# Two graph layers on eight cores: the first stage and the attention in one program block, query blocks of 256 with two key tiles in a score bank

## The edit

The first and the second program block become one. The engines run `first_sync`, `first_gpsimd` and so on, which hold the old first block's instructions, and go on with the attention without a meeting of all engines. The tiles of both are laid out so that `mq`, `mk`, `mk_end` and `warm` exist beside those of the first stage; they are cleared by GpSimd early, where the dead rows of `mk` used to be filled by DMA. The bias rows are loaded before the first stage has ended, the planes leave from four buffers instead of two, and the keys and queries of group 0 are loaded as soon as the first two of four parts are stored. All query blocks are 256 wide (13 for a group), and a job has two key tiles beside each other in its 512 columns of S; each has its own matmul. GpSimd's negation of the queries is two instructions for each block instead of seven.

```diff
-    WB = 512
-    WIDTHS = ((XT,) + (WB,) * 6, (WB,) * 6 + (XT,))
-    NBL = len(WIDTHS[0])
+    QB = XT
+    WB = 2 * QB
+    NBL = NP // QB
+    JB = NT // 2
...
-            STEPS = NG * NBL * NT * 4
-            JOBS = NG * NBL * NT
+            STEPS = NG * NBL * JB * 4
+            JOBS = NG * NBL * JB
...
+                wait(sp, s_deg, NT)
+                for gi in range(3):
+                    max_bias(sp, 0, gi)
+                for t in range(2):
+                    max_bias_end(sp, 0, t)
...
+                for tile in (*mk, mk_end, *mq, warm):
+                    pool.memset(tile[:], 0.0).then_inc(s_mz, 1)
...
+                        wait(sp, s_mz, 8)
+                        for t in range(NW // 2):
+                            wait(sp, s_oqk[t], 32)
+                        max_keys(sp, 0, 0)
+                        max_queries(sp, 0, 0, 0)
+                        max_keys_end(sp, 0)
+                        for t in range(NW // 2, NW):
+                            store_planes(sp, t)
+                        max_keys(sp, 0, 1)
+                        max_queries(sp, 0, 1, 1)
                         max_keys(sp, 0, 2)
-                        extra_loads(sp)
+                        for t in range(NW):
+                            store_values(sp, t)
                         for u in range(LEAD):
                             max_loads(sp, u)
+                            if u == 8:
...
+                                extra_loads(sp)
...
-                        def negate(n, piece):
-                            rg, a = divmod(piece + 1, 4)
-                            rows = q_blk[n % 2][64 * rg + 32:64 * rg + 56, a, 0:width(n)]
+                        def negate(n):
                             wait(pool, s_qp[n % 2], 128 * (n // 2 + 1))
-                            nc.gpsimd.tensor_scalar(rows, rows, -1.0, None, ALU.mult).then_inc(s_qn, 1)
-                            wait(pool, s_qn, 7 * (n - 1) + piece + 3)
...
+                            for rg in range(2):
+                                rows = q_blk[n % 2][64 * rg + 32:64 * rg + 56, 1 - rg:GH // 2, :]
+                                nc.gpsimd.tensor_scalar(rows, rows, -1.0, None, ALU.mult).then_inc(s_qn, 1)
+                            wait(pool, s_qn, 2 * n + 2)
...
                         for u in range(UNITS):
+                            n, late = divmod(u - LEAD, 4 * JB)
+                            if n >= 0 and late == 20 and n + 1 < NG * NBL:
+                                negate(n + 1)
...
-                            nc.scalar.activation(prob[born(j, d // 4) % QR][:, d % 4, 0:w], S[b][:, 0:w], ACT.Exp, scale=2.0).then_inc(s_e[b], 1)
+                            nc.scalar.activation(prob[born(j, d // 4) % QR][:, d % 4, :], S[b][:], ACT.Exp, scale=2.0).then_inc(s_e[b], 1)
...
-                            nc.tensor.matmul(S[b][:, 0:w], k_res[base:base + KR, d // 2, s * P:(s + 1) * P], q_blk[n % 2][base:base + KR, d // 2, 0:w],
-                                             start=False, stop=True, skip_group_check=True).then_inc(s_s[b], 1)
+                            for t in range(2):
+                                done = nc.tensor.matmul(S[b][:, t * QB:(t + 1) * QB], k_res[base:base + KR, d // 2, (2 * s + t) * P:(2 * s + t + 1) * P],
+                                                        q_blk[n % 2][base:base + KR, d // 2, :], start=False, stop=True, skip_group_check=True)
+                            done.then_inc(s_s[b], 1)
...
-                            cols = slice(w // 4 * r, w // 4 * (r + count))
+                            t = r // 2
                             for d in range(4):
-                                done = nc.tensor.matmul(O[32 * d:32 * d + 32, cols], v_pad[:, s, 4 * q + d, :], prob[born(j, q) % QR][:, d, cols],
+                                done = nc.tensor.matmul(O[32 * d:32 * d + 32, 0:QB], v_pad[:, 2 * s + t, 4 * q + d, :], prob[born(j, q) % QR][:, d, t * QB:(t + 1) * QB],
                                                         start=first, stop=True, skip_group_check=True)
```

More of the change, by code:

```diff
@@ L118, in open_ @@
                     lambda n: ctx.enter_context(nc.semaphore(n)))
-        with ExitStack() as c1:
-            sb, pb, sem = open_(c1)
+        with ExitStack() as shared:
+            sb, pb, sem = open_(shared)
             G = CORES
@@ L125, in graph_layers_kernel @@
             GW = H * PLACES
[L126 to L136, removed]
@@ L148, in graph_layers_kernel @@
[L148 to L158, removed]
@@ L159, in graph_layers_kernel @@
[L159 to L167, removed]
@@ L403, in graph_layers_kernel @@
-        with ExitStack() as shared:
-            sb, pb, sem = open_(shared)
             mq = [sb(f"mq{i}", [P, GH, 2 * P], fp16) for i in range(3)]
@@ L407, in graph_layers_kernel @@
             mk_end = sb("mk_end", [P, GH, LC], fp16)
-            adj_row = [sb(f"adj_row{i}", [P, 2 * XC], fp32) for i in range(3)]
             adj_end = [sb(f"adj_end{i}", [P, LC], fp32) for i in range(2)]
@@ L415, in graph_layers_kernel @@
             warm = sb("warm", [P, XC], fp16)
+            layer = ExitStack()
+            lsb, lpb, _ = open_(layer)
+            row = [lsb(f"row{i}", [P, NP], fp32) for i in range(RB)]
+            xs = lsb("xs", [P, NT, F], fp32)
+            hn = lsb("hn", [P, NT, F], fp32)
+            w0s = lsb("w0s", [F, F], fp32)
+            eye = lsb("ident", [P, P], fp32)
+            ones = lsb("ones", [P, P], fp32)
+            stats = lsb("stats", [P, NT, 6], fp32)
+            mv = lsb("mv", [P, NT, 2], fp32)
+            rstd = lsb("rstd", [P, NT], fp32)
+            expo = lsb("expo", [P, NT], fp32)
+            deg = lsb("deg", [P, NT], fp32)
+            dis = lsb("dis", [P, NT], fp32)
+            h_scale = lsb("h_scale", [P, NT], fp32)
+            h_bias = lsb("h_bias", [P, NT], fp32)
+            own = lsb("own", [P, WIN], fp32)
+            aggs = lsb("aggs", [F, WIN], fp32)
+            upd_s = lsb("upd_s", [P, NW, F], fp32)
+            h2 = lsb("h2", [P, NW, F], fp32)
+            hT = lsb("hT", [F, WIN + 1], fp32)
+            h_part = [lsb(f"h_part{i}", [F, WIN], fp32) for i in range(2)]
+            w_sum = lsb("w_sum", [P, 2], fp32)
+            power = lsb("power", [P, 4], fp32)
+            base = lsb("base", [P, 4], fp32)
+            scales = lsb("scales", [P, 2], fp32)
+            lsb("gap", [P, 512], fp32)
+            wT = lsb("wT", [F, 3, G, GW], fp32)
+            mask = lsb("mask", [P, 2, G], fp32)
+            planes = ExitStack()
+            psb = open_(planes)[0]
+            adj_win = psb("adj_win", [P, NT, WIN], fp32)
+            h_sel = adj_win[:, 0:G, :]
+            w_sq = psb("w_sq", [F, G * GW], fp32)
+            planes.close()
+            lsb("h_kept", [P, G, WIN], fp32)
+            qk_parts = [lsb(f"qk_parts{i}", [P, 2, 2, H, P], fp16) for i in range(NW)]
+            v_out = [lsb(f"v_out{i}", [P, H * P], fp32) for i in range(NW)]
+            agg = lpb("agg", [P, 512], fp32)
+            turned = lpb("turned", [P, 512], fp32)
+            small = lpb("small", [P, 512], fp32)
+            pj = [lpb(f"pj{i}", [P, 512], fp32) for i in range(5)]
+            NB = len(pj)
+            layer.close()
+            adj_row = [sb(f"adj_row{i}", [P, 2 * XC], fp32) for i in range(3)]
             swept = [sb(f"swept{i}", [P, 2, XC], fp16) for i in range(2)]
@@ L418, in graph_layers_kernel @@
             X = [pb(f"X{i}", [P, 2, 512], fp32) for i in range(2)]
+            s_zero, s_eye, s_cst = sem("s_zero"), sem("s_eye"), sem("s_cst")
+            s_in, s_w, s_w0, s_msk = sem("s_in"), sem("s_w"), sem("s_w0"), sem("s_mask")
+            s_ld = [sem(f"s_ld{i}") for i in range(RB)]
+            s_at, s_ac = sem("s_at"), sem("s_ac")
+            s_c, s_lnv, s_rstd = sem("s_c"), sem("s_lnv"), sem("s_rstd")
+            s_deg, s_dp, s_dis, s_hs, s_hb, s_h = sem("s_deg"), sem("s_dp"), sem("s_dis"), sem("s_hs"), sem("s_hb"), sem("s_h")
@@ new lines, in graph_layers_kernel @@
+            s_ws, s_wm, s_wb, s_wp, s_wc = sem("s_ws"), sem("s_wm"), sem("s_wb"), sem("s_wp"), sem("s_wc")
+            s_ht = sem("s_ht")
+            s_ag, s_agc, s_u, s_res, s_var, s_rs2 = sem("s_ag"), sem("s_agc"), sem("s_u"), sem("s_res"), sem("s_var"), sem("s_rs2")
+            s_h2, s_h2t, s_htc, s_part, s_sel, s_pj = sem("s_h2"), sem("s_h2t"), sem("s_htc"), sem("s_part"), sem("s_sel"), sem("s_pj")
+            s_hi, s_lo, s_vo = sem("s_hi"), sem("s_lo"), sem("s_vo")
+            s_oqk = [sem(f"s_oqk{i}") for i in range(NW)]
@@ new lines, in graph_layers_kernel, with first_sync @@
+            s_ov = sem("s_ov")
+            s_sp = sem("s_sp")
+            s_mz = sem("s_mz")
+            TURN_BANKS = [(w, a, min(4, NT - a)) for w in range(NW) for a in range(0, NT, 4)]
+            def first_sync(sp):
+                sp.dma_start(xs[:], x_own.rearrange("(t p) f -> p t f", p=P)).then_inc(s_in, 16)
+                for t in range(NT):
```

(162 more changed lines are left out.)

461 lines of the change are left out of this document (139 added, 322 removed).

## The program it belongs to

```python
# layer 0
h = relu(layernorm(x))
adj_hat = adj + eye(n)
d = (adj_hat.sum(1) + 1e-8) ** -0.5
x = x + relu((d[:, None] * adj_hat * d[None, :]) @ h @ weight)
# layer 1
h = relu(layernorm(x))
q, k, v = ((h @ W.T).reshape(d, n, 8) for W in (Wq, Wk, Wv))   # d = 128 heads
a = softmax(einsum('dnh,dmh->dnm', q, k) * d ** -0.5 + adj + adj, axis=2)
x = x + einsum('dnm,dmh->dnh', a, v).reshape(n, 8 * d) @ Wo.T
```

## The kernel as it stood

| | before |
|---|---|
| time, median of 3 runs | 2047.89 us (2047.6 to 2048.77) |
| the profiled execution's own time, and its span on the slowest core | 2054.29 us, 2052.5 us |
| spans of the 8 cores | 2039.3 to 2052.5 us |
| busy PE, DVE, ACT, POOL | 1853.8, 1765.0, 1676.2, 1219.6 us |
| 600 to 1800 us: busy share | DVE 98%, ACT 98%, POOL 72%, granted TensorE clock 1.00 |
| 165 to 215 us | PE 25.0 us, DVE 24.0 us, ACT 16.5 us, POOL 0.0 us busy |
| 215 to 330 us | PE 64.0 us, DVE 87.8 us, ACT 11.1 us, POOL 75.1 us busy, granted clock 0.57 |
| 1900 to 2000 us | PE 97.9 us, ACT 91.5 us, DVE 16.6 us busy, granted clock 0.81 |

### One profiled run, no edit

The page is one execution under the profiler, slowest core; times in us unless marked ns, Lnnn a source line. Parts: engine busy times, 40 slices in busy tenths (PEclk is TensorE's granted clock), DMA queues, the critical chain, the costliest instruction groups (busy, mean ns, idle before and its releaser), DMA issues. The chain is left out here.

```text
span 2052.5 us, 46705 instructions; the slowest of 8 cores (2039.3 to 2052.5 us)
## 1 busy us (share of the span) xinstructions
PE 1853.8 (90%) x18065; PEld 557.6 (27%) x18065; DVE 1765.0 (86%) x2912; ACT 1676.2 (82%) x3368; POOL 1219.6 (59%) x1889
## 2 busy tenths in 40 slices
PE   3445259999999999999999999999999999999997
PEld 3113013332222222222222222222222222222234
DVE  5775578999999999999999999999999999994113
ACT  3113003669999999999999999999999999999985
POOL 2220755777768677676766767677686776764000
PEclk9557559999999999999999999999999999998888
DMA  9984855534443343434454675344433434332211
GB/s 309 338 282 103 133 104 95 118 112 114 123 121 114 115 123 111 128 116 124 126 136 119 150 144 142 111 122 121 126 114 114 125 106 128 113 118 58 76 48 34
DMA packets 201878, 262.14 MB, mean 128 GB/s; under 512 B 95076, under 2 KB 133405, under 8 KB 198071
## 3 DMA queue, kind: packets, MB, share of 16 engines
q1 hardware_dynamic: 200669, 256.53, 46.2%
q10 hardware_dynamic: 986, 2.63, 0.6%
HBM read 250.83 MB, written 8.25 MB: 126 GB/s over the span
## 5 line engine op out<-in xcount | busy, mean ns | idle before, releaser
L1042 ACT ACTIVATE prob<-S 128x512 f32<-128x512 f32 (+1 forms) x2912 | 1436.6, 564 | 73.5 <-PE S L1123 54.5
L608 DVE CUSTOM_DVE_ANT_0 swept<-X,adj_row 128x1024 f16<-128x1024 f32 x1248 | 1460.8, 1220 | 41.6 <-PE X L638 23.3
L1143 PE MATMUL O<-prob,v_pad 128*32 128x256 f32 (+1 forms) x11648 | 897.4, 381 | 8.4 <-ACT o_sb L1070 8.4
L1123 PE MATMUL S<-q_blk,k_res 60*128 60x512 f16 (+1 forms) x2912 | 881.6, 372 | 2.6
L638 PE MATMUL X<-mk,mq 40*128 40x512 f16 x2496 | 753.7, 392 | 66.5 <-DMA mq<-q_planes 33.7
L567 POOL TENSOR_TENSOR sums<-sums 128x512 f32<-128x512 f32 (+4 forms) x520 | 316.3, 608 | 342.3 <-DVE sums L605 309.5
L569 POOL TENSOR_SCALAR sums<-sums 128x512 f32<-128x512 f32 (+4 forms) x520 | 364.4, 701 | 45.5
L1143 PEld LDWEIGHTS O<-prob,v_pad 128*32 128x32 f32 x11648 | 230.7, 108 | 485.1 <-issue 419.7
L572 POOL TENSOR_TENSOR sums<-sums 128x512 f32<-128x512 f32 (+3 forms) x416 | 289.2, 695 | 34.8
L638 PEld LDWEIGHTS X<-mk,mq 40*128 40x128 f16 x2496 | 148.0, 94 | 565.6 <-DVE m_part L608 352.8
L1123 PEld LDWEIGHTS S<-q_blk,k_res 60*128 60x128 f16 x2912 | 208.7, 93 | 180.5 <-ACT prob L1042 109.0
(11 more groups left out here) (106 smaller groups left out, 451.9 us busy)
## 6 DMA issues: line engine op xcount, KB each, us to landing
adj_row<-in_adj SPq DMA_DIRECT2D x156, 512.0 KB, 3.9
adj_key<-in_adj_keys SPq DMA_DIRECT2D x312, 256.0 KB, 3.6
row<-in_adj_own SPq DMA_DIRECT2D x26, 1664.0 KB, 11.5
adj_end<-in_adj SPq DMA_DIRECT2D x52, 128.0 KB, 2.1
adj_key<-in_adj_keys SPq DMA_DIRECT2D x52, 128.0 KB, 2.8
mq<-q_planes SPq DMA_DIRECT2D x52, 64.0 KB
mk<-k_planes SPq DMA_DIRECT2D x18, 128.0 KB
q_blk<-q_planes SPq DMA_DIRECT2D x36, 64.0 KB
```

The costliest lines, as they stand in the source:

```text
L608: nc.vector.tensor_tensor_reduce(out=swept[u % 2][:], in0=X[u % 2][:], in1=adj_row[gi % 3][:].rearrange("p (a b) -> p a b", a=2), scale=1. ...
L1042: nc.scalar.activation(prob[born(j, d // 4) % QR][:, d % 4, 0:w], S[b][:, 0:w], ACT.Exp, scale=2.0).then_inc(s_e[b], 1)
L1123: nc.tensor.matmul(S[b][:, 0:w], k_res[base:base + KR, d // 2, s * P:(s + 1) * P], q_blk[n % 2][base:base + KR, d // 2, 0:w], start=False, ...
L1143: done = nc.tensor.matmul(O[32 * d:32 * d + 32, cols], v_pad[:, s, 4 * q + d, :], prob[born(j, q) % QR][:, d, cols], start=first, stop=Tru ...
```

## Forecast, written ahead of the run

The prediction took ScalarE and VectorE together to bound the steady stretch, with room on TensorE. It summed 2048 - 75 (tail) - 28 (between stages) + 7 (stalls for O) + 11 (weight loads) = 1963 us, range 1935 to 2005 us.

## Measured

Run time went down by 1.6%.

| | before | after |
|---|---|---|
| time, median | 2048.33 us (2047.6 to 2048.91, 4 runs) | 2019.62 us (2011.15 to 2027.63, 4 runs) |
| ratio to before | 1 | 0.984, 95% interval 0.9801 to 0.9879 |
| spans of the 8 cores, profiled execution | 2039.3 to 2052.5 us | 1999.8 to 2025.8 us |
| exponentials, score matmuls | 2,912, 2,912 | 2,704, 5,408 |

The kernel became faster by 29 us; 85 us were forecast, and 2019.6 us lies outside the range of 1935 to 2005 us. The four times after fall into two pairs, 2011 and 2013 us, 2026 and 2028 us: in the profiled execution (2027.63 us) cores 6 and 7, and later cores 4 and 5, were granted a TensorE clock of 0.81 for 160 to 162 us in a stretch where it costs. Stage by stage I therefore compare core 0, which was never granted 0.81 in the profiles here; its span went from 2041.8 to 1999.8 us, 42 us less.

What follows compares the result with a forecast made beforehand.

Steps and rivals of the forecast that it cites:

- The first 104: Narrow 256-wide steps at the start of the attention: VectorE paced them anyway, so making them full costs nothing.
- The tail, 75 us: After the last unit, 104 narrow steps disappear and 84 full ones stay; about 75 us saved of 78 us of ScalarE.
- The start, 28 us from the seam between the first stage and the attention: Between the stages, GpSimd idle 55 us and TensorE waiting 33.7 us for mq; early loads and clearing return 28 us.
- The doubled weight loads, 11 us: Two extra 93 ns loads a step mostly disappear in TensorE's waits; 0.7% of 1,284 steps charged, 11 us.
- the rival of a slower kernel, 2191 us: TensorE is in truth full, both added loads exposed, 239 us, giving 2191 us; chance of slower by over 0.2%: 0.04.
- More query blocks, 7 us for stalls at the copy of O: 26 instead of 14 query blocks bring 12 more stalls for O of 0.6 us each, 7 us.

## Review

### Why the prediction was wrong

The kernel got faster because 104 half-empty steps left the tail (72 us on core 0) and the first sweep came 32 us earlier. That it got faster by 29 us and not by 85 goes back mainly to one step of the forecast. Of the 104 steps at the start of the attention, which were 256 columns wide and became 512 wide, it said: "The first 104 were paced by VectorE anyway, so full ones cost nothing there." That step failed. On core 0 that stretch (units 67 to 172) took 124.4 us before and 163.3 us after, 39 us more, which is over half of what the shorter tail gave. The forecast took it that VectorE would go on setting the pace, as in the later stretch with full steps. But here the kernel also issues filler matmuls, whose result nobody reads, to keep TensorE's clock up, one or two in each unit; I counted neither them nor what full steps leave free.

- **The fillers, 20 us.** With 256-wide steps a unit with its filler took 1.155 us, paced by VectorE. With full steps TensorE needs 1.434 us for the same unit, 0.33 us of it the filler, and paces both others. With the 95 single fillers of steps 14 to 109 left out, these units took 1.198 us each, the stretch 142.9 us instead of 163.3, and the kernel 1991.4 us instead of 2019.6. On core 0 the span fell by 23 us (1999.8 to 1976.5). That the medians differ by more, 28 us, fits the clock of 0.81 (below), but no run separates the two.
- **A fall of the clock, 12 us.** At the start of the full steps a small store waited 6.9 us among key loads that had been moved ahead of it; TensorE idled 5.5 us, and the granted clock went from 1.00 to 0.50 (2.4 to 1.2 GHz) for 20 us. With these loads four steps later, as in the kernel before, ScalarE waited 1.3 us for the store, the clock stayed at 1.00, and the stretch took 150.9 us instead of 163.3. The change had moved the loads (from steps 4 and 8 to 0 and 4, in lines of the diff that are not among those printed), and the forecast has no term for it.
- The rest of the 39 us, 163.3 - 20.4 - 12.4 - 124.4 = 6 us, is about what 105 units at 1.20 instead of 1.155 us cost (5 us). That is arithmetic on two separate runs; fillers and loads were not changed together.

The other steps:

- **The tail, 75 us: near.** 104 narrow steps after the last sweep disappear; the tail went from 153.7 to 81.7 us, 72 us. The 78 us behind the forecast were read on a core at a clock of 0.81; on core 0 the same 208 exponentials took 73.8 us. The full steps left there are 74 (147 exponentials) and not 84, but before as well as after, so the difference stands.
- **The start, 28 us from the seam between the first stage and the attention: mis-sized.** The first sweep came 32 us earlier, more than forecast, but the 68 leading units took 113.2 instead of 102.1 us, so 21 us were left. With the merge alone the kernel took 2036.5 us, 14 us less than the 2050.5 us of the kernel before that ran beside it. In the leading units of the new kernel VectorE waited 19.6 us for a bias row (10.2 before), and TensorE 15.6 us for the rows of adj that 128 queries of one more head need (3.3 before). That these are the loads queued behind the stores of v I infer from the order of the queue; no run tried it.
- **The doubled weight loads, 11 us and the rival of a slower kernel, 2191 us.** They cost next to nothing: with two matmuls for each score tile in the kernel before and nothing else changed, it took 2053.3 us, ratio 1.0013 (0.9989 to 1.0038), and from unit 172 on 3 us more on core 0. The term was too large, and the rival, with both loads exposed, had them at 239 us.
- **More query blocks, 7 us for stalls at the copy of O: too large.** TensorE's wait for that copy grew from 8.4 to 10.3 us, 2 us. The pace of the steady stretch went from 1.195 to 1.200 us a unit, 5.5 us in all, against the 7 + 11 us of both terms.
- **The change to the second group of heads, 4 us: no term.** Units 700 to 790 took 114.2 instead of 110.2 us on core 0. With the merge alone they took 110.2 us, with the new query blocks alone 117.3 us, so this comes with the query blocks. No run tried which load or wait it is.
- **The clock of 0.81 in the steady stretch: not foreseen.** Before, the 164 us that two cores spent at that clock fell into the tail, which lasted 161.8 us on core 6 against 153.7 us on core 0. After, it met the sweeps of core 6 from 433 us on. There full steps with a filler took 1.67 us (units 143 to 177) and full steps without one 1.30 us (units 200 to 250), against 1.434 and 1.198 us at 1.00: at 0.81 a full step is slower even without the filler. This is part of why the medians differ by 29 us and core 0's spans by 42.

The Trainium skill says in "Perfetto Trace Analysis", section "Identifying the Most-Contended Engine", that the busy share of matmuls is not a good measure of how close TensorE is to its limit, as they are pipelined. The traces agree: from 390 to 450 us on core 0 TensorE was busy for 59.64 us in the kernel before, with VectorE setting the pace, and for 59.99 us in the new one, where it was itself the limit. What told them apart was who waited: VectorE was busy for 60.00 against 51.55 us, and TensorE's weight loads for the fillers waited 11.2 us for VectorE before and not at all after.

### What to carry to other kernels

Work that is only there to keep an engine's clock up is free only while that engine has room: when a change fills the steps around it, price it again, stage by stage. Take a stage's pace from that stage, with everything that is issued in it. Look also for small transfers that gate an engine, and at which large loads a change puts in front of them: 5.5 us of waiting cost 12 us here, as the clock fell with it.

### What the runs showed of the hardware

In a wait of TensorE of 5.5 us the granted clock fell from 1.00 to 0.50. On core 0 it came back after 20.5 and 23.9 us in two runs that issue two fillers a unit there, and after 23.9 us in the run without any. The clock fell with shorter pauses too: where the new kernel changes to the second group of heads, the clock of core 0 fell at 1210.2 us and came back 3.4 us later, though no single pause of TensorE there was over 0.8 us (busy TensorE, granted clock, DMA share, GB/s):

```profile
1205.00:1210.00 5.00, 3.98 (x46) 1.00 0.99 333
1210.00:1215.00 5.00, 4.37 (x40) 0.66 0.94 322
```

The Trainium skill describes in "TensorE: Matmul & The Clock Gate", Part 1, a clock that is halved by default and released by activity. The fall agrees: in the new kernel TensorE was busy for 1.59 and 2.86 us in the slices from 310 to 315 and 315 to 320 us, and the clock went to 0.59 in the second and 0.50 behind it. The return is slower than that sounds: from 320 to 335 us TensorE was recorded as busy for all of 15 us and the clock stayed at 0.50. What released it then is not shown.

The long stretches at a clock of 0.81 lasted 160 to 164 us. This is the slowest core of the new kernel, core 6 (window, its length, then busy time and instructions of PE, PEld, DVE, ACT and POOL, granted clock, DMA share, GB/s):

```profile
350.00:430.00 80.00, 79.99 (x832) 31.13 (x829) 66.73 (x108) 65.89 (x123) 46.90 (x70) 1.00 0.36 98
433.00:593.00 160.00, 159.44 (x1633) 59.14 (x1631) 138.87 (x220) 135.52 (x256) 96.71 (x142) 0.81 0.33 100
600.00:1200.00 600.00, 595.30 (x7066) 239.29 (x7065) 585.27 (x980) 588.70 (x1132) 419.44 (x633) 1.00 0.46 123
```

The same page of the Trainium skill, under its peak-current limiter, has a whole die held at 13/16 of the clock once three of its cores run dense matmuls, for as long as the load lasts. The level agrees (0.81), the extent does not: all eight cores ran the same dense work at 1.00 for most of the time, and in this profile only cores 6 and 7 (433 to 593 us), and at another time cores 4 and 5 (1749 to 1911 us), were held back for long. In the run with the key loads four steps later, the stretches of the two pairs overlapped (1072 to 1235 and 1099 to 1261 us). What sets it off stays open.
